# VectorE's order in a fused vision-transformer layer: the residual sum and statistics ahead of k's rounding, and the normalisation ahead of k's second and third parts

## The chip, the cores and the metric

The program runs on one core of one Trainium2 chip. The metric is the device time of one execution in microseconds. The kernel before took 1729.32 us (median of 3 runs, 1728.31 to 1733.75).

## The reference, cut to what matters

64 images are cut into 196 tokens of 768 numbers each and go through one layer of attention with low-rank q, k and v and a rotation of half of q and k, and one feed-forward layer with weights reduced to their signs.

```python
h = patches(x) @ W                                   # 64 x 196 x 256
xn = layernorm(h)
q, k, v = low_rank(xn)                               # 16 heads, 8 plain and 8 rotated numbers each for q and k
y = softmax(mask(q @ k.T * scale)) @ v
h = h + y @ Wc                                       # the residual sum
z = layernorm(h)                                     # statistics and normalisation
out = h + gelu(z @ binarize(w1).T + b1) @ binarize(w2).T + b2
```

## The kernel before, in words

The 64 images are worked through in 32 chunks of two images (392 tokens, four tiles of 98 tokens each). Five engines run five separate programs, one instruction after the other, and meet only in semaphores. Each program is a `body(c)` that is written out for the first and last chunks and is otherwise a loop. There is no scheduler: the order on each engine is the order of the code.

In `body(c)` an engine works on several chunks at once. Chunk c is in attention, chunk n = c + 1 gets its q, k and v, chunk m = c + 2 gets its tokens, chunk b = c - 1 gets its output projection, residual sum, second layer norm and the first half of the feed-forward layer, and chunk c - 2 gets the second half of it.

On TensorE (PE) a body is: 24 score fills for the row maxima (`scores`, L644, L648 and L653), with the second feed-forward product (L772) in between; q and k of the next chunk (L602); tokens (L556); the transposed scores and the weighting with v (L686, L703, L722, L725); the output projection of chunk b in two halves, one into a bank of `dense` and one into a bank of `far` (`project_out`, L741); tokens again; v's first part (L619); the turn of the normalised chunk b (`turn_ffn`, L578); the rest of v for the first image; the turn of the tokens (L567); the first feed-forward product (`ffn_up`, L759); v for the second image; and then the next body's score fills. Fill 0 waits for `stack_loaded`, which is the DMAs that bring all parts of q and k. Fill f from 4 on waits for row maximum f - 3 to be done, since four banks are in use.

On VectorE (DVE) a body is: 24 row maxima (`row_max`, L1132); small work for the mask's guard rows; the final sum of chunk c - 2; the division of y; the rotation of q and k (L1160 to L1169); then the part that the change touches; then statistics of the next tokens (L1072), and the split of the gelu's output into a high and a low part (`split_g`, L1214 and L1217).

q and k (four rows of 128 x 392 numbers, two for q, which is side 0, and two for k, which is side 1) are kept as three bf16 parts each, so that their product has nearly fp32 precision. For each side DVE runs four instructions: `split_qk` rounds the rotated half (L1178, a cast; ScalarE has rounded the plain half) and subtracts the first part from the number (L1181), `middle_part` rounds the rest (L1186), and `last_part` subtracts again (L1191).

The three parts of k are not used by PE where they stand. SyncE's program (SP) stores each part to `parts_kept` in HBM (`store_part`, L441), and when the store has landed loads it back in another layout into `k_stack` (`load_rows`, L451): three times for the first part, two times for the second, once for the third. SP's queue is in order as well. For k it is: store part 0, store part 1, three loads of part 0, store part 2, two loads of part 1, one load of part 2, and then one small load of three guard rows into `q_stack` (L470). The loads and that last one raise `stack_loaded`.

For chunk b, DVE adds the projection to the kept h in two halves (`residual`, L1117, waits for `proj_done`), takes statistics (L1072, L1079) and adds epsilon (L1084). GpSimd (POOL) raises that to the power -1/2 (`power`, L1324), and DVE normalises (`normalise`, L1093, waits for `rstd_done`). PE's `turn_ffn` waits for it, ScalarE rounds the result (L926), and DVE takes the low part (`split_turned`, L1107, waits for ScalarE). `ffn_up` waits for that low part.

Of the kernel before, what the change touches and what calls it, by code (L numbers as in the profile page):

```python
# [242 lines left out]
def there(chunk):  # L243

    return not isinstance(chunk, int) or chunk >= 0
# [7 lines left out]
def run_chunks(nc, ctx, sb, w):  # L253
# [813 lines left out]
    def _(dve):  # L1067
        SWAP = [p ^ 16 for p in range(32)]

        def stats_of(i, h, tiles):  # L1070
            for t in tiles:
                dve.bn_stats(stats[i][:, t, :], h[:, t, :]).then_inc(stats_done[i].sem, 1)  # L1072
# [48 lines left out]
        def row_max(c, f):  # L1121
            image, r = divmod(f, 12)
            dve.wait_ge(fill_done.sem, fill_done.count(c, f + 1))
            if f == 0:
                if there(c - 1):
                    dve.wait_ge(max_turned.sem, max_turned.all(c - 1))
            if r < 4:
                half, heads, queries, keys = 0, slice(4 * r, 4 * r + 4), LOW, LOW
            else:
                half, heads, queries, keys = 1, slice(2 * (r - 4), 2 * (r - 4) + 2), HIGH, T  # L1130
            count = heads.stop - heads.start
            dve.tensor_reduce(negmax[0:queries, half, heads, image],  # L1132
                              max_banks[f % 4][0:queries, 0:count * keys].rearrange("q (h k) -> q h k", h=count),
                              AX.X, ALU.max, negate=True).then_inc(max_done.sem, 1)

        def split_guard(c):
            dve.wait_ge(max_turned.sem, max_turned.all(c))
            if there(c - 1):
                dve.wait_ge(guard_loaded.sem, guard_loaded.all(c - 1))
            src = value_bank[0:HEADS * PER, 0:T]  # L1140
            dve.tensor_copy(guard[:, 0, :], src).then_inc(guard_split.sem, 1)
            dve.wait_ge(guard_split.sem, guard_split.count(c, 1))
            dve.tensor_tensor(guard_rest[:, :], src, guard[:, 0, :], ALU.subtract).then_inc(guard_rest_done.sem, 1)
            dve.wait_ge(guard_rest_done.sem, guard_rest_done.count(c, 1))
            dve.tensor_copy(guard[:, 1, :], guard_rest[:, :]).then_inc(guard_split.sem, 1)
            dve.wait_ge(guard_split.sem, guard_split.count(c, 2))
            dve.tensor_tensor(guard[:, 2, :], guard_rest[:, :], guard[:, 1, :], ALU.subtract).then_inc(guard_split.sem, 1)

            dve.wait_ge(guard_split.sem, guard_split.count(c, 3))
            dve.memset(guard_rest[0:1, 0:1], 0.0).then_inc(guard_rest_done.sem, 1)  # L1150

        def swap(n, side):

            ready = known(dve, qk_ready.count(n, 2 * side + 2))
            summed = known(dve, rope_done.all(n - 1)) if side == 0 and there(n - 1) else None
            dve.wait_ge(const_done.sem, CONSTS)
            dve.wait_ge(qk_ready.sem, ready)
            if summed is not None:
                dve.wait_ge(rope_done.sem, summed)
            dve.stream_shuffle(turned[:, side, :], qk[:, 2 * side + 1, :], SWAP).then_inc(swapped_done.sem, 1)  # L1160

        def times_tables(n, side):
            dve.wait_ge(swapped_done.sem, swapped_done.count(n, side + 1))
            dve.tensor_tensor(qk[:, 2 * side + 1, :], qk[:, 2 * side + 1, :], w["cos"][:, :], ALU.mult).then_inc(times_done.sem, 1)
            dve.tensor_tensor(turned[:, side, :], turned[:, side, :], w["sin"][:, :], ALU.mult).then_inc(times_done.sem, 1)

        def rotate(n, side):
            dve.wait_ge(times_done.sem, times_done.count(n, 2 * side + 2))
            dve.tensor_tensor(qk[:, 2 * side + 1, :], qk[:, 2 * side + 1, :], turned[:, side, :], ALU.add).then_inc(rope_done.sem, 1)  # L1169

        def split_qk(n, side):

            at = slice(2 * side, 2 * side + 2)
            dve.wait_ge(rope_done.sem, rope_done.count(n, side + 1))
            if side == 0:
                if there(n - 1):
                    dve.wait_ge(stack_loaded.sem, stack_loaded.all(n - 1))
            dve.tensor_copy(part[0][:, 2 * side + 1, :], qk[:, 2 * side + 1, :]).then_inc(part0_done.sem, 1)  # L1178
            dve.wait_ge(plain_done.sem, plain_done.count(n, side + 1))
            dve.wait_ge(part0_done.sem, part0_done.count(n, side + 1))  # L1180
            dve.tensor_tensor(qk[:, at, :], qk[:, at, :], part[0][:, at, :], ALU.subtract).then_inc(rest_done.sem, 1)  # L1181

        def middle_part(n, side):
            at = slice(2 * side, 2 * side + 2)
            dve.wait_ge(rest_done.sem, rest_done.count(n, side + 1))
            dve.tensor_copy(part[1][:, at, :], qk[:, at, :]).then_inc(part1_done.sem, 1)  # L1186

        def last_part(n, side):
            at = slice(2 * side, 2 * side + 2)
            dve.wait_ge(part1_done.sem, part1_done.count(n, side + 1))  # L1190
            dve.tensor_tensor(part[2][:, at, :], qk[:, at, :], part[1][:, at, :], ALU.subtract).then_inc(part2_done.sem, 1)  # L1191

        def invert(c):
            dve.wait_ge(sums_loaded.sem, sums_loaded.all(c))
            dve.reciprocal(sums[:, :], sums[:, :]).then_inc(recip_done.sem, 1)

        def divide(c):
            dve.wait_ge(y_loaded.sem, y_loaded.all(c))
            dve.wait_ge(den_loaded.sem, den_loaded.all(c))
            dve.tensor_tensor(y[:, :, :], y[:, :, :], den[:, :, :], ALU.mult).then_inc(y_done.sem, 1)  # L1200
            dve.wait_ge(y_done.sem, y_done.all(c))
            if there(c - 1):
                dve.wait_ge(proj_done.sem, proj_done.all(c - 1))
            dve.tensor_copy(y_hi[:, :, :], y[:, :, :]).then_inc(y_hi_done.sem, 1)
            dve.wait_ge(y_hi_done.sem, y_hi_done.all(c))
            dve.tensor_tensor(y_lo[:, :, :], y[:, :, :], seen(y_hi[:, :, :]), ALU.subtract).then_inc(y_lo_done.sem, 1)
# [12 lines left out]
        def finish(b):  # L1219
            for u in range(2):  # L1220
                dve.wait_ge(down_turned.sem, down_turned.count(b, u + 1))
                at = slice(2 * u, 2 * u + 2)
                dve.tensor_tensor(h1[:, at, :].rearrange("q t d -> q (t d)"), dense[u][0:Q, 0:2 * D],
                                  h1[:, at, :].rearrange("q t d -> q (t d)"), ALU.add).then_inc(out_ready.sem, 1)

        def body(c, attend=True, front=True, tok=True, prefetch=True, ffn=True, late=True):
            n, m, b = c + 1, c + 2, c - 1
            if attend:
                for f in range(FILLS):
                    row_max(c, f)  # L1230
                    if ffn and f == INVERT_AT:
                        invert(b)
                split_guard(c)
            elif ffn:
                invert(b)
            if late:
                finish(c - 2)
            if ffn:
                divide(b)
            if front:  # L1240
                swap(n, 0)
                swap(n, 1)
                times_tables(n, 0)
                times_tables(n, 1)
            if front:
                rotate(n, 0)
                split_qk(n, 0)
                middle_part(n, 0)
                last_part(n, 0)
                rotate(n, 1)  # L1250
                split_qk(n, 1)
            if ffn:
                residual(b)
                stats_of(1, h1, range(TILES))
                moments_of(1, b)
            if front:
                middle_part(n, 1)
            if ffn:
                normalise(b)
            if front:  # L1260
                last_part(n, 1)
            if ffn:
                split_turned(1, b)
            if tok:
                dve.wait_ge(h_ready.sem, h_ready.all(m))
                stats_of(0, h_new, range(TILES))
                moments_of(0, m)
            if ffn:
                split_g(b, 0)
            if tok:  # L1270
                shift_front(m)
            if ffn:
                for pair in range(2, KH, 2):
                    split_g(b, pair)
# [171 lines left out]
```

## Time and profile before

| | |
|---|---|
| median of 3 runs | 1729.32 us |
| the profiled execution's own time | 1725.83 us |
| its span, first to last instruction | 1724.1 us |
| granted TensorE clock, mean | 0.973 |
| busy PE / DVE / ACT / POOL | 91% / 84% / 60% / 40% |
| DMA packets | 231.02 MB, mean 134 GB/s |

The profile is of one execution. The span is 1.7 us shorter than the time of that execution. A busy PE is a PE with matmuls in flight, so two engines here, PE and DVE, are nearly always at work, and shares alone don't tell which of them holds up the other. The idle times of a few tenths of a microsecond in the rows below, and what ended them, tell that. In the rows, a number in brackets with an arrow is how long the engine sat idle before the instruction, and what it had waited for.

### The profile page before, as it was taken

To read this page: it belongs to the slowest core of one execution; us is meant where nothing else is said; L and a number is where in the kernel's file an instruction comes from. 1 tells how busy PE (TensorE), PEld (TensorE's weight loads), DVE (VectorE), ACT (ScalarE), POOL (GpSimd) and SP (SyncE) were. 2 spreads that over 40 slices of the span, in tenths; PEclk is the share of its full clock that TensorE was granted. 3 is DMA by queue.
4 is the path that set the end of the run, shared out by engine and by line. 5 is a ranking of instruction groups with operands and counts; after the bars stand their busy time and mean duration, and the time that the engine had idled before them with its cause. 6 is when DMAs were issued, how large, how long until landed. Compare 5 with 4: busy or idle time off the path is not lost.

```text
span 1724.1 us, 47459 instructions
## 1 busy us (share of the span) xinstructions
PE 1568.0 (91%) x15168; PEld 1421.5 (82%) x15168; DVE 1454.2 (84%) x3114; ACT 1037.8 (60%) x2171; POOL 681.4 (40%) x725
## 2 busy tenths in 40 slices
PE   6657999999999999999999999999999999999774
PEld 6646888888888888888988888888988888888764
DVE  4556899899898998998989988998899889999833
ACT  0234676667666766666666766676667666766441
POOL 2233543444334534444345444543454444432220
PEclk9878999999999999999999999999999999999986
DMA  5234455544444555444445555444445454444311
GB/s 212 85 110 126 128 154 155 159 137 133 134 132 129 151 155 158 140 137 133 137 122 151 155 154 150 134 128 144 123 142 154 152 155 133 129 120 126 111 31 37
DMA packets 128020, 231.02 MB, mean 134 GB/s; under 512 B 31905, under 2 KB 110339, under 8 KB 116867
## 3 DMA queue, kind: packets, MB, share of 16 engines
q1 hardware_dynamic: 127974, 230.42, 44.2%
q8 instruction: 27, 0.44, 0.1%
q14 instruction: 19, 0.16, 0.0%
HBM read 150.42 MB, written 65.07 MB: 125 GB/s over the span
## 4 chain that ended last, share of the span: by engine, by line
PE 50%; DVE 19%; issue 15%; POOL 4%; ACT 4%; DMA 3%; DVEq 1%; SPq 1%; ACTq 0%; POOLq 0%
PE dense L772 9%; PE dense L556 8%; PE score L602 3%; DVE g_hi L1214 3%; PE near L602 3%; DVE g_lo L1217 3%; PE score L653 3%; PE value_bank L722 2%; PE far L653 2%; PE score L619 2%; PE dense L741 2%; DMA g<-shares 2%; PE far L741 2%; DVE qk L1169 2%; POOL e_near L1352 2%
## 5 line engine op out<-in xcount | busy, mean ns | idle before, releaser
L1346 POOL TENSOR_SCALAR_AFFINE_SELECT e_far<-e_far 128x512 f32<-128x512 f32 x256 | 199.3, 778 | 366.3 <-ACT e_far L956 365.3
L1331 POOL TENSOR_TENSOR x_lo<-x_raw,x_hi 128x1176 fp32r<-128x1176 f32 x62 | 165.9, 2698 | 203.2 <-ACT x_hi L887 203.2
L1324 POOL TENSOR_TENSOR rstd<-shifted,minus_half 98x4 f32<-98x4 f32 x64 | 75.0, 1172 | 394.4 <-DVE shifted L1084 394.4
L956 ACT ACTIVATE e_far<-far 128x392 f32<-128x392 f32 x352 | 165.9, 499 | 86.6 <-PE far L686 86.4
L1132 DVE TENSOR_REDUCE negmax<-score 116x2 f32<-116x392 f32 (+1 forms) x384 | 188.8, 524 | 20.8 <-PE score L653 10.9
L772 PE MATMUL dense<-g_hi,sign 128*128 128x392 f32 x512 | 194.5, 380 | 0.2
L1132 DVE TENSOR_REDUCE negmax<-far 116x2 f32<-116x392 f32 (+1 forms) x384 | 187.5, 527 | 5.5 <-PE far L648 5.3
L1352 POOL TENSOR_SCALAR_AFFINE_SELECT e_near<-e_near 68x272 f32<-68x272 f32 x256 | 188.3, 736 | 0.0
L772 PE MATMUL dense<-g_lo,sign 128*128 128x392 f32 x512 | 174.5, 341 | 0.0
L556 PE MATMUL dense<-x_hi,tok_hi 128*128 128x392 f32 x384 | 137.2, 357 | 9.7 <-PEq L101 9.7
L1217 DVE TENSOR_TENSOR g_lo<-g,g_hi 128x392 fp32r<-128x392 f32 x256 | 132.3, 556 | 0.0
L556 PE MATMUL dense<-x_hi,tok_lo 128*128 128x392 f32 x384 | 131.6, 343 | 0.0
L556 PE MATMUL dense<-x_lo,tok_hi 128*128 128x392 f32 x384 | 131.5, 343 | 0.0
L966 ACT ACTIVATE xn<-dense,b,alpha 128x392 f32<-128x392 f32 x64 | 43.1, 673 | 126.8 <-PE dense L772 126.8
L686 PE MATMUL far<-q_stack,k_stack 99*128 99x196 bf16 x704 | 104.4, 253 | 7.3 <-DMA q_stack<-guard 3.0
L1169 DVE TENSOR_TENSOR qk<-qk,turned 128x392 f32<-128x392 f32 x64 | 106.7, 1667 | 0.0
L960 ACT ACTIVATE e_near<-near 68x272 f32<-68x272 f32 x256 | 101.6, 397 | 6.7 <-PE near L703 6.7
L1072 DVE BATCH_NORM_STATS2 stats<-h_new 98x6 f32<-98x256 f32 x128 | 45.0, 414 | 62.6 <-ACT h_new L901 62.6
L772 PEld LDWEIGHTS dense<-g_hi,sign 128*128 128x128 f32 x512 | 96.6, 189 | 0.9 <-ACT g L985 0.9
L893 ACT COPY h_turned<-dense 128x392 f32<-128x392 f32 x64 | 31.3, 489 | 109.1 <-PE dense L556 109.1
L772 PEld LDWEIGHTS dense<-g_lo,sign 128*128 128x128 f32 x512 | 96.9, 189 | 0.0
L985 ACT ACTIVATE g<-far,b,alpha 128x392 f32<-128x392 f32 x128 | 83.8, 676 | 19.7 <-DVE g_lo L1217 11.0
(190 smaller groups left out, 5021.2 us busy)
## 6 DMA issues: line engine op xcount, KB each, us to landing
x_raw<-x_in SPq DMA_DIRECT2D x32, 1176.0 KB, 6.2
parts_kept<-part SPq DMA_DIRECT2D x192, 196.0 KB, 2.4
q_stack<-parts_kept SPq DMA_DIRECT2D x192, 196.0 KB
k_stack<-parts_kept SPq DMA_DIRECT2D x192, 196.0 KB
h_kept<-h_new SPq DMA_DIRECT2D x32, 392.0 KB
g<-o_sums SPq DMA_DIRECT2D x256, 49.0 KB, 2.2
g<-shares SPq DMA_DIRECT2D x128, 98.0 KB
h_now<-h_kept SPq DMA_DIRECT2D x32, 392.0 KB
```

What stands on the lines that cost most here:

```text
L556: mm = pe.matmul(dense[kd][:, 0:N], b[:, k, kd * P:(kd + 1) * P], a[:, k, :], start=(i == 0), stop=(i == len(steps) - 1))
L602: mm = pe.matmul(qk_banks[m % 2][:, 0:N], a[:, k, m * P:(m + 1) * P], b[:, k, :], start=(i == 0), stop=(i == len(steps) - 1))
L686: mm = pe.matmul(far_banks[unit % 3][:, j * T:(j + 1) * T], k_stack[0:ROWS + GUARD, h, at:at + P], q_stack[0:ROWS + GUARD, h, at:at + T], ...
L772: mm = pe.matmul(dense[k][:, 0:N], w["sign2"][:, m, k * P:(k + 1) * P], a[:, m, :], start=(m == 0 and a is g_hi), stop=(m == KH - 1 and a ...
L956: act.activation(e_far[:, i % E_SLOTS, 2 * pair:2 * pair + 2, :].rearrange("k h q -> k (h q)"), far_banks[(2 * i + pair) % 3][:, 0:2 * T], ...
L960: act.activation(e_near[0:KEYS[1], i % E_SLOTS, :, :].rearrange("k h q -> k (h q)"), near[0:KEYS[1], 0:4 * KEYS[1]], ACT.Exp).then_inc(exp ...
L1132: dve.tensor_reduce(negmax[0:queries, half, heads, image], max_banks[f % 4][0:queries, 0:count * keys].rearrange("q (h k) -> q h k", h=count),
L1169: dve.tensor_tensor(qk[:, 2 * side + 1, :], qk[:, 2 * side + 1, :], turned[:, side, :], ALU.add).then_inc(rope_done.sem, 1)
L1217: dve.tensor_tensor(g_lo[:, m, :], g[:, m % G_SLOTS, :], seen(g_hi[:, m, :]), ALU.subtract).then_inc(g_lo_done.sem, 1)
L1331: pool.tensor_tensor(x_lo[:, at, :], x_raw[:, at, :], seen(x_hi[:, at, :]), ALU.subtract).then_inc(x_lo_done.sem, 1)
L1346: pool.affine_select(out=tile, in_=tile, compare_op=ALU.is_ge, fill=0.0, base=0, pattern=[[0, 4], [1, P]], channel_multiplier=-1).then_inc ...
L1352: pool.affine_select(out=tile, in_=tile, compare_op=ALU.is_ge, fill=0.0, base=0, pattern=[[0, 4], [1, KEYS[1]]], channel_multiplier=-1).th ...
```

## The change

In `body` on VectorE alone, three groups of instructions change places. The rounding of k's first part and the subtraction behind it (`split_qk(n, 1)`) go behind the residual sum and the statistics of chunk b. The rounding of k's second part (`middle_part(n, 1)`) goes behind the normalisation of chunk b. Nothing is added or taken away, and the programs of the other four engines are the same.

```diff
                 rotate(n, 1)
-                split_qk(n, 1)
             if ffn:
                 residual(b)
                 stats_of(1, h1, range(TILES))
                 moments_of(1, b)
             if front:
-                middle_part(n, 1)
+                split_qk(n, 1)
             if ffn:
                 normalise(b)
             if front:
+                middle_part(n, 1)
                 last_part(n, 1)
             if ffn:
                 split_turned(1, b)
```

VectorE's row in the loop's body before, from k's rotation (L1169) to the first low part of the normalised chunk (L1107):

```order
L1169 TENSOR_TENSOR qk<-qk,turned 128x392
L1178 CAST part<-qk 128x392
L1181 TENSOR_TENSOR qk<-qk,part 128x784
L1117 TENSOR_TENSOR h<-dense,h_now 98x512
L1117 TENSOR_TENSOR h<-far,h_now 98x512
L1072 BN_STATS stats<-h 98x6 x4
L1079 BN_AGGR moments<-stats 98x2 x4
L1084 TENSOR_SCALAR shifted<-moments 98x4
L1186 CAST part<-qk 128x784
L1093 TENSOR_SCALAR xn<-h,moments,rstd 98x256 x4
L1191 TENSOR_TENSOR part<-qk,part 128x784
L1107 TENSOR_TENSOR xn_lo<-value_bank,xn_hi 128x392
```

The same place with the change:

```order
L1169 TENSOR_TENSOR qk<-qk,turned 128x392
L1117 TENSOR_TENSOR h<-dense,h_now 98x512
L1117 TENSOR_TENSOR h<-far,h_now 98x512
L1072 BN_STATS stats<-h 98x6 x4
L1079 BN_AGGR moments<-stats 98x2 x4
L1084 TENSOR_SCALAR shifted<-moments 98x4
L1178 CAST part<-qk 128x392
L1181 TENSOR_TENSOR qk<-qk,part 128x784
L1093 TENSOR_SCALAR xn<-h,moments,rstd 98x256 x4
L1186 CAST part<-qk 128x784
L1191 TENSOR_TENSOR part<-qk,part 128x784
L1107 TENSOR_TENSOR xn_lo<-value_bank,xn_hi 128x392
```

The cast and the subtraction of k's first part moved from in front of the two residual sums to the place between L1084 and L1093, and the cast of the second part from there to behind L1093. This holds in the 30 bodies in which there is both a chunk n and a chunk b (c = 1 to 30).

## Rows read from the trace of the kernel before

**Rows 1.** Timeline of DVE in one chunk: start us, us, instruction.

```profile
819.51 0.68 DVE L1178 CAST part<-qk 128x392 bf16<-128x392 f32 x1
...
822.41 0.68 DVE L1117 TENSOR_TENSOR h<-far,h_now 98x512 f32<-98x512 f32 x1
...
824.93 0.56 DVE L1186 CAST part<-qk 128x784 bf16<-128x784 f32 x1
826.39 1.38 DVE L1093 TENSOR_SCALAR xn<-h,moments,rstd 98x256 f32<-98x256 f32 x4 [0.90 <-POOL rstd L1324]
827.69 0.97 DVE L1191 TENSOR_TENSOR part<-qk,part 128x784 bf16<-128x784 f32 x1
828.94 0.57 DVE L1107 TENSOR_TENSOR xn_lo<-value_bank,xn_hi 128x392 fp32r<-128x392 f32 x1 [0.28 <-ACT xn_hi L926]
```

**Rows 2.** Timeline of PE in the same chunk.

```profile
822.09 0.28 PE L741 MATMUL far<-wc_lo,y_hi 128*98 128x256 f32 x1
...
827.70 0.28 PE L619 MATMUL score<-wv_lo,xn_hi 128*128 128x256 f32 x1
827.83 0.56 PE L578 MATMUL value_bank<-ident,xn 98*128 98x98 f32 x4
...
830.08 0.42 PE L759 MATMUL far<-xn_hi,sign 128*128 128x392 f32 x1
...
837.27 0.30 PE L644 MATMUL score<-mask_bf,ident_bf 80*80 80x320 bf16 x1
...
839.70 0.78 PE L653 MATMUL score<-k_stack,q_stack 128*116 128x196 bf16 x4 [0.29 <-DVE negmax L1132]
```

**Rows 3.** Timeline of SP's DMA issues in the same chunk.

```profile
825.57 0.37 SPq L441 DMA_DIRECT2D parts_kept<-part  x1
...
827.04 1.78 SPq L451 DMA_DIRECT2D k_stack<-parts_kept  x3
828.98 0.46 SPq L441 DMA_DIRECT2D parts_kept<-part  x1
829.54 1.12 SPq L451 DMA_DIRECT2D k_stack<-parts_kept  x2
...
832.41 0.48 SPq L451 DMA_DIRECT2D k_stack<-parts_kept  x1
832.94 0.46 SPq L470 DMA_DIRECT2D q_stack<-no_guard  x1
```

**Rows 4.** Timelines of SP and PE where PE waits for the stack, first two chunks.

```profile
96.78 0.45 SPq L470 DMA_DIRECT2D q_stack<-no_guard  x1
...
100.29 0.46 PE L644 MATMUL score<-mask_bf,ident_bf 80*80 80x320 bf16 x1 [13.90 <-DMA q_stack<-no_guard]
...
148.25 0.46 SPq L470 DMA_DIRECT2D q_stack<-no_guard  x1
...
151.48 0.49 PE L644 MATMUL score<-mask_bf,ident_bf 80*80 80x320 bf16 x1 [6.99 <-DMA q_stack<-no_guard]
```

**Rows 5.** Timeline of POOL's power (and of DVE beside the second) at three places.

```profile
825.19 1.17 POOL L1324 TENSOR_TENSOR rstd<-shifted,minus_half 98x4 f32<-98x4 f32 x1 [3.01 <-DVE shifted L1084]
...
194.62 2.28 POOL L1324 TENSOR_TENSOR rstd<-shifted,minus_half 98x4 f32<-98x4 f32 x1 [6.72 <-DVE shifted L1084]
...
195.00 1.03 DVE L1217 TENSOR_TENSOR g_lo<-g,g_hi 128x392 fp32r<-128x392 f32 x2
...
1698.43 1.01 POOL L1324 TENSOR_TENSOR rstd<-shifted,minus_half 98x4 f32<-98x4 f32 x1 [39.85 <-DVE shifted L1084]
```

**Rows 6.** Timeline of DVE, k's split with nothing beside it, first chunk.

```profile
82.69 0.36 DVE L1178 CAST part<-qk 128x392 bf16<-128x392 f32 x1
83.16 0.98 DVE L1181 TENSOR_TENSOR qk<-qk,part 128x784 f32<-128x784 f32 x1
```

**Rows 7.** Timeline of PE and DVE in the last chunk, DVE waiting for the projection.

```profile
1695.42 0.28 PE L741 MATMUL far<-wc_lo,y_hi 128*98 128x256 f32 x1
1695.74 0.69 DVE L1117 TENSOR_TENSOR h<-far,h_now 98x512 f32<-98x512 f32 x1 [1.11 <-PE far L741]
```

## The prediction, made before the changed kernel had run

> **What bounds the kernel now.** I read the page first: PE is busy 91% and DVE 84% of the span, so either can be the bound, and the question is what ends last in the stretch that changes. So I took the timelines of one steady chunk, engine by engine, and looked for starts that fall together.
>
> DVE rounds k's first part from 819.51 and starts the second residual sum at 822.41 [rows 1]. PE's last projection matmul ends at 822.09 + 0.28 = 822.37 [rows 2]. In the last chunk, where DVE really waits for it, the sum starts 1695.74 - (1695.42 + 0.28) = 0.04 us behind that end [rows 7], and 822.37 + 0.04 = 822.41. So the sum starts already at the first moment at which it can. What DVE does ahead of it is free.
>
> From there a chain runs: statistics, POOL's power, normalisation (826.39 + 1.38 = 827.77), and PE's turn L578 at 827.83 [rows 1, 2]. The matmul ahead of that turn started at 827.70, and matmuls of its kind follow each other by some 0.12, so PE waits next to nothing for the chain, and the chain has next to no slack. The reader is to see here that the two are level.
>
> The third line is k's. DVE's parts go over SP to HBM and back, and PE's first score fill, at 837.27, wants them all. The last of these DMAs is issued at 832.94 [rows 3]. Where PE demonstrably waited for it, the fill came 151.48 - 148.25 = 3.23 and 100.29 - 96.78 = 3.51 us behind the issue [rows 4]. I take their mean, 3.37: in the steady chunk the stack is there at 836.31, 0.96 us before PE wants it. Behind the fills PE waits another 0.29 for DVE's first row maximum, at 839.70 [rows 2]. So the first fill could start as late as 837.27 + 0.29 = 837.56 at no cost, and k's line has 1.25 us to give.
>
> **The change part by part.** Nothing is added, so all of it is order. The sums are made against the profiled execution's 1725.83 us (span 1724.1); the median of the runs is 3.5 higher.
>
> *The residual sum and statistics go ahead of k's first part.* They stay where they are, at 822.41, because PE sets that. DVE now idles ahead of them in place of the cast and the subtraction. Gain 0; if the modelled end of PE is off, 0 to 0.1 us each way.
>
> *k's first part goes between the statistics and the normalisation.* Before, the cast L1186 stood there at 824.93, and then DVE idled 0.90 for POOL's power [rows 1]. Now L1178 starts at 824.93. With nothing beside it, L1181 starts 83.16 - 82.69 = 0.47 behind L1178 and takes 0.98 [rows 6], so it runs from 825.40 to 826.38. POOL is through with its masks by then. An instruction that waits for nothing starts 0.08 before the end of the one before it (L1191 at 827.69, L1093 ends at 827.77 [rows 1]), so the normalisation starts at 826.30 if the power is there. The power started at 825.19 and took 1.17 beside the cast of 0.56; alone it takes 1.01 [rows 5]. The shorter cast ends at 825.29, so I take 1.01, and the power ends at 826.20. The idle time was just wide enough for the split. The normalisation comes 0.09 earlier, and PE can use at most the 827.83 - 827.70 - 0.12 = 0.01 that it waits. I count 0; ends are -0.09 per chunk, if the rows' starts hide more of a wait than I see, and +0.89 (rival 2).
>
> *The low part of the normalised chunk is a little late.* `middle_part` starts at 827.60 (826.30 + 1.38 - 0.08), and L1191 0.60 later (its cast of 0.56 and a gap), 828.20 to 829.17. L1107 can start at 829.09, where it started at 828.94: 0.15 late. With it `ffn_up` (830.08 before) and all PE work up to the fills slip by 0.15. The 0.29 at 839.70 takes that up. Cost 0; were that cover gone, 0.15 per chunk, 4.5 us.
>
> *k's second part is late, and SP's queue with it.* This is the term of the forecast. The cast L1186 now ends at 827.60 + 0.56 = 828.16, where it ended at 825.49. Its store was issued 0.08 later (825.57 [rows 3]), so now at 828.24. Queued behind that store on SP are the three loads of part 0, which were held back until part 0 had landed, the store of part 2, and everything after. Part 0's store (now about 825.4) has landed by 828.2 with the page's 2.4 us. So:
> - three loads of part 0 at 828.24 + 0.56 = 828.80 (829.54 - 828.98)
> - store of part 2 at +1.94 (828.98 - 827.04) = 830.74, where it was issued at 828.98; DVE has had the part since 829.17
> - load of part 2 at +3.43 (832.41 - 828.98) = 834.17
> - the guard rows' load at +0.53 (832.94 - 832.41) = 834.70
> - PE's first fill at +3.37 = 838.07.
>
> Against the 837.56 that costs nothing that is 0.51 us late. Behind the fills PE is then the engine that sets the pace, so this goes into the period. In 30 bodies: 30 x 0.51 = 15.3 us.
>
> Two of the steps are unsure. The 3.43 from the store of part 2 to its load is its landing behind three loads of 196 KB; the store of part 1 now stands close before those loads, which adds 0 to 0.4 (its own time in the queue). If nothing is queued ahead, the page's median landing of 2.4 holds instead, 1.03 less. The last step has 3.23 and 3.51. Per chunk, all favourable: 0.51 - 1.03 - 0.14, below 0, so no loss. All unfavourable: 0.51 + 0.4 + 0.14 = 1.05, so 31.5 us. I take the measured 3.43, since the pattern in front of the store is the same as before: three loads and then it.
>
> Here the trace is to be set against a rule. The guard rows' load moves 36.8 KB, and PE waited 3.23 us for it [rows 4]. The Trainium skill (DMA: Bandwidth & Descriptors, section Anatomy of one DMA, a fit for DMAs issued from GpSimd) puts a DMA at about 2.0 us fixed and its bytes at 436 GB/s. By that it would be 2.1 us for the load and 2.5 for the store of part 2, an estimate of 835.9 for the first fill, and no loss at all. The trace does not agree with the rule for transfers behind others in one queue, and I go by the rows; rival 1 is what would happen if the rows were not typical.
>
> **The rivals.**
>
> *1. The stack is still in time (not slower).* Place: SP's queue from 830.74 on. If the store of part 2 lands in 2.4 us, not 3.43, and the last load in 3.23, the first fill can start at 836.90, ahead of 837.56. This decides from 0.51 us saved on. Then the period is as before, or up to 0.09 shorter by the earlier normalisation: 1726.6 to 1729.3, say 1728. For it: the page's median landing. Against it: 828.98 to 832.41, measured in just this place.
>
> *2. POOL's power is shut out by k's split.* At 194.62 the power took 2.28 us, not 1.01, and it ended 0.87 us behind the end of DVE's pair of subtractions (195.00 + 1.03 = 196.03) [rows 5]. So DVE instructions in a row can hold POOL off until the last has ended. Now such a pair stands right there. The power would end at 826.38 + 0.87 = 827.25, the normalisation start at 827.28, 0.89 later than before. PE, the feed-forward product, DVE's splits and the row maxima would all follow, and k's second part would be 0.98 later, so its 0.51 becomes 0.60. Per chunk 1.49, 44.7 us: 1774. For it: that row. Against it: in the steady chunk the power got in behind a cast (1.17 us), and now there is a gap of 0.11 between the cast's end and L1181, near the moment at which POOL asks.
>
> The Trainium skill (SBUF — State Buffer, section Who interferes with whom) has it that the two engines share a port pair, that a cast or a subtraction with both inputs in SBUF takes it, and that the second to issue is blocked until the first is through. The long power agrees with that rule.
>
> *3. The move gains, since it takes DVE's cast and subtraction out of the time of POOL's masks.* The cast took 0.68 at 819.51 and takes 0.36 alone [rows 1, 6]. But the time that DVE wins there is idle time in front of 822.41, and PE's turn has no more than 0.01 to gain. At 0.09 per chunk it would be 2.7 us, under what can be measured.
>
> **How the numbers follow.** Forecast (k's second part late by 0.2 to 1.05 us per chunk at the fills): 60%, 1729.32 + 15.3 = 1744.6; its own range is 1735 to 1761. Rival 1: 22%, at 1728. Rival 2: 11%, at 1774. The rest, 7%, is split between a gain that I don't see and a mixture of delays. About 0.3%, 5 us, is what a measurement can tell here from no change. Of rival 1 nearly all is within that: same 20%, faster 5%, slower 75%. The range leaves out rival 2 and a little on either side: 1727 to 1762.
>
> **What would show it.** In the changed profile PE's L644 (fill 0) waits for the guard rows' load in nearly every chunk, some 0.5 us each, where it hardly did. SP's store of part 2 is issued 1.8 us later beside the normalisation, about 4.4 us behind its start. Idle time of DVE appears ahead of the residual sums, and the 0.90 ahead of L1093 is gone, with the power near 1.01. If the power is at 2 us or more, rival 2 holds. If fill 0 never waits and the row maximum still holds up L653 at its 0.29, rival 1 holds. A period that grows with neither wait would make all of it wrong.

## The result, and the profile with the change

| | before | with the change |
|---|---|---|
| median of 6 runs, us | 1732.54 (1728.31 to 1735.17) | 1751.99 (1748.82 to 1758.25) |
| ratio, 95% interval | | 1.0118 [1.0096, 1.0141] |
| the profiled execution / its span, us | 1725.83 / 1724.1 | 1748.82 / 1747.1 |
| granted TensorE clock, mean | 0.973 | 0.971 |

The kernel is slower by 1.2%, 19.5 us by the medians and 23.0 us by the two profiled executions. 1744.6 was predicted, with 1727 to 1762 as the range.

PE's longest row of waits with the change, from 250 to 1600 us (what waits, for what: us in all, how many waits, the longest), with two rows of DVE's waits behind it:

```profile
PE score L644 <- DMA q_stack<-no_guard: 37.2, 28, 2.6
...
DVE h L1117 <- PE dense L741: 31.8, 25, 1.5
DVE h L1117 <- PE far L741: 18.6, 26, 0.7
```

In the kernel before, the same view of the same stretch has no row in which PE waits at L644. It has these two, which the changed kernel has not:

```profile
PE score L653 <- DVE negmax L1132: 7.3, 25, 0.3
PE value_bank L578 <- DVE xn L1093: 7.5, 8, 1.0
```

So PE, which at the fills had waited for nothing but a small 0.3 us ahead of L653, now stands at fill 0 in every chunk, on average 1.3 us, until the guard rows' load has landed. The idle time in front of DVE's residual sums is the other new thing. Both were named beforehand as what would show the forecast. What lies behind fill 0 is told by the timelines of one steady chunk, the one whose second residual sum starts at 487.88. Its rows on DVE and POOL (start us, us, instruction, idle time before it in brackets) answer to [rows 1, 5]:

```profile
487.88 0.69 DVE L1117 TENSOR_TENSOR h<-far,h_now 98x512 f32<-98x512 f32 x1 [0.73 <-PE far L741]
...
490.41 0.36 DVE L1178 CAST part<-qk 128x392 bf16<-128x392 f32 x1
490.87 0.98 DVE L1181 TENSOR_TENSOR qk<-qk,part 128x784 f32<-128x784 f32 x1
491.76 1.38 DVE L1093 TENSOR_SCALAR xn<-h,moments,rstd 98x256 f32<-98x256 f32 x4
493.06 0.56 DVE L1186 CAST part<-qk 128x784 bf16<-128x784 f32 x1
...
490.67 1.01 POOL L1324 TENSOR_TENSOR rstd<-shifted,minus_half 98x4 f32<-98x4 f32 x1 [3.87 <-DVE shifted L1084]
```

And on SP and PE, answering to [rows 2, 3]:

```profile
493.69 0.37 SPq L441 DMA_DIRECT2D parts_kept<-part  x1
494.27 1.77 SPq L451 DMA_DIRECT2D k_stack<-parts_kept  x3
496.20 0.46 SPq L441 DMA_DIRECT2D parts_kept<-part  x1
...
500.18 0.48 SPq L451 DMA_DIRECT2D k_stack<-parts_kept  x1
500.71 0.46 SPq L470 DMA_DIRECT2D q_stack<-no_guard  x1
...
504.27 0.33 PE L644 MATMUL score<-mask_bf,ident_bf 80*80 80x320 bf16 x1 [1.24 <-DMA q_stack<-no_guard]
...
506.26 0.50 PE L653 MATMUL score<-k_stack,q_stack 128*116 128x196 bf16 x4
```

Counted from the second residual sum (k's first, second and third parts are 0, 1 and 2 here), in the chunk of [rows 1 to 3] and in this one:

| us behind the second residual sum | before | predicted | with the change |
|---|---|---|---|
| normalisation starts (L1093) | 3.98 | 3.89 | 3.88 |
| part 1's cast ends (L1186) | 3.08 | 5.75 | 5.74 |
| part 1's store issued | 3.16 | 5.83 | 5.81 |
| part 0's loads | 4.63 | 6.39 | 6.39 |
| part 2's store | 6.57 | 8.33 | 8.32 |
| part 2's last load | 10.00 | 11.76 | 12.30 |
| guard rows' load | 10.53 | 12.29 | 12.83 |
| fill 0 starts (L644) | 14.86 | 15.66 | 16.39 |
| L653 starts | 17.29 | 17.80 | 18.38 |

Down to part 2's store the steps are as computed, to 0.02 us or less. From there each is later than computed.

The period is where the steps come together. The second residual sums at the start of the steady stretch and at its end are, before and then with the change:

```profile
331.76 0.68 DVE L1117 TENSOR_TENSOR h<-far,h_now 98x512 f32<-98x512 f32 x1
1606.71 0.68 DVE L1117 TENSOR_TENSOR h<-far,h_now 98x512 f32<-98x512 f32 x1
```

```profile
338.80 0.69 DVE L1117 TENSOR_TENSOR h<-far,h_now 98x512 f32<-98x512 f32 x1 [0.71 <-PE far L741]
...
1626.67 0.68 DVE L1117 TENSOR_TENSOR h<-far,h_now 98x512 f32<-98x512 f32 x1
```

26 periods lie between: (1606.71 - 331.76) / 26 = 49.04 us before, (1626.67 - 338.80) / 26 = 49.53 with the change. The steady part has cost 12.9 us, 0.50 in each of 26, 7.0 had come before it, and 3.0 came behind it, 23.0 together.

### The profile page after: what moved, and what is told of

Same layout as the page of the kernel before. It is cut to its first block, busy times and chain, and to the rows that moved or that the text cites. A ratio compares the mean times of both kernels' runs of the same rounds, so it can differ in the third digit from the quotient of the medians.

```text
span 1747.1 us, 47459 instructions
## 1 busy us (share of the span) xinstructions
PE 1564.6 (90%) x15168; PEld 1422.7 (81%) x15168; DVE 1438.2 (82%) x3114; ACT 1042.5 (60%) x2171; POOL 659.6 (38%) x725
## 4 chain that ended last, share of the span: by engine, by line
PE 47%; DMA 16%; issue 13%; DVE 9%; SPq 6%; POOL 3%; ACT 2%; DVEq 0%; ACTq 0%; POOLq 0%
PE dense L772 11%; DMA parts_kept<-part 8%; DMA q_stack<-no_guard 6%; PE dense L556 5%; SPq L451 5%; PE score L602 4%; PE near L602 3%; PE score L653 2%; PE far L653 2%; PE dense L741 2%; PE far L741 2%; PE value_bank L722 2%; DVE xn L1093 2%; POOL e_near L1352 2%; PE far L686 2%
## 5 line engine op out<-in xcount | busy, mean ns | idle before, releaser
L1346 POOL TENSOR_SCALAR_AFFINE_SELECT e_far<-e_far 128x512 f32<-128x512 f32 x256 | 203.4, 795 | 386.7 <-ACT e_far L956 385.9
L1324 POOL TENSOR_TENSOR rstd<-shifted,minus_half 98x4 f32<-98x4 f32 x64 | 69.9, 1092 | 409.2 <-DVE shifted L1084 409.2
L1352 POOL TENSOR_SCALAR_AFFINE_SELECT e_near<-e_near 68x272 f32<-68x272 f32 x256 | 167.2, 653 | 0.0
L1169 DVE TENSOR_TENSOR qk<-qk,turned 128x392 f32<-128x392 f32 x64 | 103.0, 1609 | 0.0
L644 PE MATMUL score<-mask_bf,ident_bf 80*80 80x320 bf16 x128 | 40.3, 320 | 66.4 <-DMA q_stack<-no_guard 64.4
```

The lines of the kernel that those rows point to most:

```text
L1346: pool.affine_select(out=tile, in_=tile, compare_op=ALU.is_ge, fill=0.0, base=0, pattern=[[0, 4], [1, P]], channel_multiplier=-1).then_inc ...
L1352: pool.affine_select(out=tile, in_=tile, compare_op=ALU.is_ge, fill=0.0, base=0, pattern=[[0, 4], [1, KEYS[1]]], channel_multiplier=-1).th ...
```

## The experiments

**The theories.** A, which the forecast rested on: the loss is k's tail, that is, part 1's cast behind the normalisation delays the store of part 2 and the loads on SP, and PE waits at fill 0; the residual sum gains nothing. B: the loss is the idle time of DVE that now stands ahead of the residual sum; k's split no longer fills it and is then done when DVE is needed elsewhere. Where an expectation names a further theory, it says what that is. Each edit is against the kernel before or the changed kernel, as its line says. All ratios are to the kernel before, on the same chip.

### Only k's split moved

Against the kernel before: `split_qk` goes behind the statistics, `middle_part` stays ahead of the normalisation.

```diff
                 rotate(n, 1)
-                split_qk(n, 1)
             if ffn:
                 residual(b)
                 stats_of(1, h1, range(TILES))
                 moments_of(1, b)
             if front:
+                split_qk(n, 1)
                 middle_part(n, 1)
```

> Only k's first rounding moves behind the statistics; the second part's cast stays ahead of the normalisation. Theory A (SP's queue): the cast of part 2 ends at about +4.6 us behind the second residual sum where the changed kernel has +5.7, the store of part 2's remainder comes from L1191 at about +6.8, near the +6.6 to +7.3 of the kernel before, so fill 0 waits for the stack hardly or not at all. Instead the normalisation starts about 0.5 us late, since 0.6 of casting stands in its way, and PE's turn L578 waits for it. Ratio 1.004 to 1.010, L644 waiting under 5 us in total. Theory B (the loss is VectorE's idle time ahead of the residual sums, in whatever form): that idle time is the same as in the changed kernel, so 1.010 to 1.014.

Measured: 1729.46 us, 0.9994 [0.9983, 1.0005]. PE's waits from 250 to 1600 us:

```profile
PE value_bank L578 <- DVE xn L1093: 9.5, 27, 0.4
PE score L653 <- DVE negmax L1132: 6.0, 21, 0.3
PE score L644 <- DMA q_stack<-no_guard: 2.2, 2, 1.5
```

The timeline of DVE in one chunk (its second residual sum at 483.56):

```profile
483.56 0.69 DVE L1117 TENSOR_TENSOR h<-far,h_now 98x512 f32<-98x512 f32 x1 [0.72 <-PE far L741]
486.09 0.35 DVE L1178 CAST part<-qk 128x392 bf16<-128x392 f32 x1
486.55 0.98 DVE L1181 TENSOR_TENSOR qk<-qk,part 128x784 f32<-128x784 f32 x1
487.56 0.57 DVE L1186 CAST part<-qk 128x784 bf16<-128x784 f32 x1
488.04 1.38 DVE L1093 TENSOR_SCALAR xn<-h,moments,rstd 98x256 f32<-98x256 f32 x4
```

The idle time ahead of the residual sum is the same as in the changed kernel, and nothing is lost, so theory B falls. Fill 0 hardly waits, as A has it, but A's ratio of 1.004 to 1.010 was missed as well. The normalisation is 488.04 - 483.56 = 4.48 behind the sum, 0.5 later than before, and PE waits for it in all 27 chunks. Most single periods are indeed 0.5 longer than most of the kernel before, about 49.45 against 48.95. But six of the 26 are near 48.71, 0.6 shorter than the longer kind of period of the kernel before (49.33), and the mean is up by only 0.16 (49.20). The profiled execution is the longest of the twelve (1734.55), so this mean is rather high. Something gave back the 0.5. That was the first sign that the split had cost something in its old place; the section on the prediction tells what.

### Only the second part moved

Against the kernel before: `split_qk` stays ahead of the residual sum, `middle_part` goes behind the normalisation.

```diff
             if ffn:
                 residual(b)
                 stats_of(1, h1, range(TILES))
                 moments_of(1, b)
-            if front:
-                middle_part(n, 1)
-            if ffn:
                 normalise(b)
             if front:
+                middle_part(n, 1)
                 last_part(n, 1)
```

> Only the second part's cast moves, behind the normalisation; the split of k's first part stays ahead of the residual sums. Theory A: the whole stack wait of the changed kernel is there (L644 waits 1 to 1.5 us per chunk, about 40 us in total over the profile), since the cast ends at the same +5.7; and the chunks in which the residual sum comes 0.37 late in the kernel before keep that. Ratio 1.012 to 1.018. Theory B: no idle time of VectorE ahead of the residual sums, so no loss: 0.998 to 1.003.

Measured: 1745.04 us, 1.0092 [1.0079, 1.0105], most of the loss of the whole change. The waits:

```profile
PE score L644 <- DMA q_stack<-no_guard: 29.3, 27, 2.1
```

PE waits at fill 0 in every chunk, 1.1 us on average, although DVE's order ahead of the residual is untouched. The second part is what makes the stack late, as A says, and B, which expected 0.998 to 1.003, falls again. The ratio is below the 1.012 to 1.018 that A expected.

### The guard rows' load early

Against the changed kernel, in SP's `load_stack`; DVE's order is that of the change.

```diff
                 for i in range(3):
                     load_rows(n, 0, i)
+                sp.dma_start(q_stack[ROWS:ROWS + GUARD, :, :], no_guard).then_inc(stack_loaded.sem, 16)
...
-                sp.dma_start(q_stack[ROWS:ROWS + GUARD, :, :], no_guard).then_inc(stack_loaded.sem, 16)
```

> The changed kernel with one line of SyncE's program moved: the guard rows' load is issued behind q's loads and no longer last. Theory A: the last landing is then that of part 2's load, issued at +12.2 us and landed 2.5 to 3.0 later, +14.7 to +15.2, against +16.1 now; fill 0 waits 0 to 0.4 us where it waited 1.4. Nearly all of the loss is back: ratio 0.997 to 1.003. Theory B: SyncE's order is no part of it, 1.010 to 1.014.

Measured: 1710.20 us, 0.9875 [0.9860, 0.9891], faster than the kernel before by 1.3%. PE's row of the same view, and SP's rows of one chunk:

```profile
PE score L644 <- DMA k_stack<-parts_kept: 1.8, 3, 0.7
...
475.07 0.46 SPq L465 DMA_DIRECT2D q_stack<-no_guard  x1
476.97 3.31 SPq L441 DMA_DIRECT2D parts_kept<-part  x2
480.38 1.78 SPq L451 DMA_DIRECT2D k_stack<-parts_kept  x3
482.32 0.46 SPq L441 DMA_DIRECT2D parts_kept<-part  x1
482.88 3.79 SPq L451 DMA_DIRECT2D k_stack<-parts_kept  x3
```

With the last, small load out of the tail, k's last load is the end of it, and fill 0 waits 3 times instead of 28. 37.2 us of waits became 1.8, and nothing of DVE was touched, as A has it. The time went beyond what A had expected, which was no more than the loss given back. The period is 48.73, 0.31 below that of the kernel before. So DVE's new order seems to gain once the stack is in time; the experiment with VectorE's order of before, below, tests that.

### The guard rows' load early, and the stores ahead of the loads

Against the experiment just told: k's three stores are issued ahead of all six loads.

```diff
-                for i in range(3):
-                    store_part(n, 1, i)
-                    if i > 0:
-                        load_rows(n, 1, i - 1)
-                load_rows(n, 1, 2)
+                for i in range(3):
+                    store_part(n, 1, i)
+                for i in range(3):
+                    load_rows(n, 1, i)
```

> The changed kernel with SyncE's program in another order: the guard rows' load behind q's loads, and k's three stores ahead of its six loads. Theory A: part 2 is stored at about +6.9 and loaded at about +10.5, everything has landed by +13.5, over 1 us before PE wants it, so fill 0 never waits. What the move of VectorE's instructions gains is then seen by itself: the power at 1.01 us, the normalisation 0.09 earlier, and no chunk with a late residual sum (8 of 25 have one of 0.37 before). Ratio 0.994 to 0.998. Theory B: 1.010 to 1.014.

Measured: 1706.24 us, 0.9866 [0.9852, 0.9881]. SP and then PE in one chunk (second residual sum at 471.23):

```profile
472.29 0.46 SPq L465 DMA_DIRECT2D q_stack<-no_guard  x1
474.18 4.23 SPq L441 DMA_DIRECT2D parts_kept<-part  x3
478.51 3.68 SPq L451 DMA_DIRECT2D k_stack<-parts_kept  x6
...
486.24 0.33 PE L643 MATMUL score<-mask_bf,ident_bf 80*80 80x320 bf16 x1
...
488.46 0.78 PE L652 MATMUL score<-k_stack,q_stack 128*116 128x196 bf16 x4
```

In this chunk fill 0 is 15.01 behind the residual sum and does not wait (lines here are one lower: L643 is fill 0, L652 the first score product behind the fills). The period is 48.45 in the mean: single ones are near 48.15 or 48.89, where the kernel before has 48.95 or 49.33. The ratio is below the 0.994 to 0.998 that A expected: here too the move of VectorE's instructions gained more than had been thought. The interval overlaps that of the experiment before it, so the order of stores and loads has no gain of its own that could be told. This kernel was run again:

> e4 once more, beside e5 and e6 on one chip: 0.985 to 0.988 by either theory; it is there for the ratio to e5 and e6.

Measured: 1710.76 us, 0.9881 [0.9861, 0.9900], period 48.49.

### The same on SP, with VectorE's order of before

Against the kernel before: the guard rows' load early and k's stores ahead of its loads, as in the fourth experiment, and nothing else.

> VectorE's order as in the kernel before, SyncE's order as in e4 (guard rows' load behind q's loads, k's stores ahead of its loads). Theory A (SyncE's queue binds in the changed kernel and not in the kernel before): the steady period stays at the 49.05 us of the kernel before, since fill 0 did not wait there; only the first two or three chunks, where it did, get a few us back. Ratio 0.995 to 0.999, and the distance to e4 is what the move of VectorE's instructions is worth by itself: about 0.3 to 0.5 us per chunk, from the chunks in which the residual sum stood behind k's split. Theory C (all of e4's gain is SyncE's order, the move is worth nothing): 0.985 to 0.988, as e4.

Measured: 1726.63 us, 0.9964 [0.9951, 0.9977]. Its period is 49.03, that of the kernel before; of the 3.2 us less in its span (1720.9), 2.5 are there already at the first residual sum (181.50 us, before 183.96). In the kernel before the stack was not the limit, so an earlier stack brings nothing in the steady part, and the reading by which SP's edit alone had won falls. Beside it, under the same order of SP and on the same chip, stands the kernel run again above: 0.9881. The two intervals do not touch. The change on VectorE is worth some 0.8% (0.9881 / 0.9964) where the stack is in time, and costs 1.2% where it is not.

### The stores ahead of the loads, the guard rows' load last

Against the changed kernel, the same edit of `load_stack` as in the fourth experiment, without moving the guard rows' load.

> The changed kernel with only k's three stores ahead of its six loads; the guard rows' load stays last. By Theory A the store of part 2 is issued at about +6.9 and its load at about +10.4 in place of +12.2, the guard rows' at +10.9, landed by +14.4: in time without the guard rows being moved. Ratio 0.985 to 0.992. If the guard rows' load itself was the matter, this stays at 1.00 or above.

Measured: 1723.37 us, 0.9949 [0.9931, 0.9966]. SP and PE in one chunk:

```profile
478.15 4.22 SPq L441 DMA_DIRECT2D parts_kept<-part  x3
482.47 3.67 SPq L451 DMA_DIRECT2D k_stack<-parts_kept  x6
486.18 0.46 SPq L469 DMA_DIRECT2D q_stack<-no_guard  x1
...
491.24 0.33 PE L643 MATMUL score<-mask_bf,ident_bf 80*80 80x320 bf16 x1 [0.90 <-DMA q_stack<-no_guard]
```

This missed what was expected. The last DMA is issued 486.18 - 475.20 = 10.98 behind the residual sum, 1.85 sooner than with the change, but PE starts 491.24 - 486.18 = 5.06 us after its issue, where it was 504.27 - 500.71 = 3.56 with the change. In this stretch PE still waited 24.9 us at fill 0, in 27 chunks. The expectation took the issue for the thing that had to be sooner; with six loads of 196 KB issued right ahead of it, the small load waits for them. The DMA packets in the trace show it: the last packet of these seven loads ends at 489.72, 3.54 behind the small load's issue, and with the change at 502.85, 2.14 behind it. Beside the fourth kernel run again, which has the small load early and was measured on the same chip at 0.9881, its place at the end costs 0.7%.

## Why the prediction came out as it did

The forecast was the right case and close in size, 1744.6 against 1751.99. Its sum, 30 x 0.51, hid errors that go both ways.

*"What DVE does ahead of it is free": wrong.* This is the step that failed in kind. It was read from one chunk, whose residual sum starts 0.04 behind PE's last projection matmul. The neighbour chunks are not all like it. These are PE and DVE of the kernel before in the chunk whose sum starts at 479.33:

```profile
477.89 0.28 PE L741 MATMUL far<-wc_lo,y_hi 128*98 128x256 f32 x1
```

```profile
475.24 1.37 DVE L1169 TENSOR_TENSOR qk<-qk,turned 128x392 f32<-128x392 f32 x1
476.64 1.06 DVE L1178 CAST part<-qk 128x392 bf16<-128x392 f32 x1
477.80 1.00 DVE L1181 TENSOR_TENSOR qk<-qk,part 128x784 f32<-128x784 f32 x1
478.73 0.68 DVE L1117 TENSOR_TENSOR h<-dense,h_now 98x512 f32<-98x512 f32 x1
479.33 0.68 DVE L1117 TENSOR_TENSOR h<-far,h_now 98x512 f32<-98x512 f32 x1
```

PE's last matmul ends at 477.89 + 0.28 = 478.17, and the second sum could have started at 478.21. It starts at 479.33, 1.12 later, since the cast and the subtraction of k's first part stand ahead of it and run until 478.80. Of the 26 sums that end the steady periods, 7 are 1.15 to 1.17 behind PE's end. The last is 3.12 behind it, and the others nearly all 0.04 to 0.06. The periods that end at the 7 are 49.33, nearly all the others 48.95. PE's attention had come 0.75 us early in them, and DVE made 0.37 us late of it.

With the change the sum starts 0.04 behind PE in all but two: 0.26 in one, and 1.64 in the last. The 1.12 taken away in 7 chunks of 26 is 7 x 1.12 / 26 = 0.3 us per chunk. The means agree: with the change, q's products (L602) start 0.80 later behind the residual sum, and the next residual sum only 0.50. The experiment with only the split moved shows the same: normalisation 0.5 late, mean period only 0.16 longer.

What the two courses differ in stands in PE's rows. These are L722 in the chunk that ends at 479.33, and then in the next one, which has the usual course:

```profile
474.04 0.54 PE L722 MATMUL value_bank<-e_far,values 128*32 128x196 f32 x8
```

```profile
522.30 0.54 PE L722 MATMUL score<-e_far,values 128*32 128x196 f32 x8 [0.47 <-POOL e_near L1352]
524.09 0.54 PE L722 MATMUL value_bank<-e_far,values 128*32 128x196 f32 x8 [0.56 <-POOL e_near L1352]
```

In the usual course PE waits 1.03 us at L722 for POOL's masks of the attention weights, in the early one 0.19, and this holds in each of the 7 and in each of the 17 of 48.95. So POOL's masks are on the path of PE, and k's split stood beside them. POOL's masks run beside the cast at 476.64:

```profile
476.15 0.75 POOL L1352 TENSOR_SCALAR_AFFINE_SELECT e_near<-e_near 68x272 f32<-68x272 f32 x1
476.85 0.63 POOL L1346 TENSOR_SCALAR_AFFINE_SELECT e_far<-e_far 128x512 f32<-128x512 f32 x1
```

The cast takes 0.36 alone [rows 6], 0.68 at 819.51 [rows 1] and 1.06 at 476.64. The subtraction behind it takes 0.98 alone, and 1.59 in the chunk of [rows 1], at 820.29, again beside masks. The Trainium skill (SBUF — State Buffer, section Who interferes with whom) has it that a cast can take the port pair that VectorE shares with GpSimd, and that the engine that issues second is blocked until the other's instruction is done. That the two get longer beside POOL's masks agrees with that rule; no run here took the masks away to prove it.

With the stack in time, the new order of VectorE pays by both courses. Between the fifth experiment (old order) and the fourth kernel run again (new order), the usual period goes from 48.97 to 48.89 and the early one from 49.34 and more to 48.15, and the early course comes 12 times in 26 instead of 3. The means are 49.03 and 48.49. Rival 3 had named the masks, but put the gain aside with "idle time in front of 822.41" and priced it at 0.09 per chunk; here it is 0.54. The same timeline of a few more chunks would have shown the late sums.

*The split fits in DVE's idle 0.90: right.* The power took 1.01 at 490.67, the normalisation started at 3.88 against 3.89 computed. Rival 2, the power shut out by the split, is ruled out: the power took 2.28 in no chunk at this place. The low part of the normalised chunk was computed to slip by 0.15; L759 slipped by 0.13 in the mean, so that step holds too.

*The order of k's stores and loads on SP: right as far as part 2's store,* all to 0.02 us.

*Part 2's landing behind three loads, 3.43: 0.5 too small.* Before, it was 832.41 - 828.98 = 3.43 [rows 3]. With the change it is 500.18 - 496.20 = 3.98, and 3.97 in the mean of the steady chunks, up from 3.47 before. The text had "0 to 0.4" for part 1's store right ahead and then took 0. That the close store is the cause is argued and not shown.

*Guard rows to fill, 3.37: 0.2 too small.* In the chunk shown 3.56, in the mean 3.60. [Rows 4] held 3.23 and 3.51, both from the first chunks, and their mean was taken for the steady ones. The landings in the trace split the 3.56: the last one of the stack is at 504.06, 3.35 behind the issue, and PE starts 0.21 behind that. In the kernel before, the last landing in the chunk of [rows 3] is at 836.26, where 836.31 had been computed, so the slack of about 1 us was read rightly.

*Fill 0 may start up to 0.29 late at no cost: too small, twice.* L653 started 839.70 - 837.27 = 2.43 behind fill 0 [rows 2], and with the change 506.26 - 504.27 = 1.99. So the cover there was 0.44. The idle time in brackets, 0.29, had been taken for it, but that starts at a modelled end; start against start would have shown the 0.44. And behind fill 4 PE had waited a second time for row maxima: L653's four matmuls took 0.78 at 839.70 [rows 2], and with the change 0.50 at 506.26. So L653 came 1.14 late in the mean, but q's products, behind the remaining fills, 0.80, that is 0.3 less. "x4 0.78" stood in the prediction's own row, and it was not asked why a group of four small matmuls took so long.

*30 equal bodies: the first and the last were dearer.* The 3 periods behind the first residual sum cost 6.6 us, not 1.5. There the kernel before was itself at the stack's limit, as this row of it shows, so the delay had no slack to use:

```profile
248.72 0.33 PE L644 MATMUL score<-mask_bf,ident_bf 80*80 80x320 bf16 x1 [0.20 <-DMA q_stack<-no_guard]
```

That is not all of it: the three cost 2.8, 0.2 and 3.6. In the first and the third of them the loads of part 0 came 8.04 and 7.66 behind the residual sum, not 6.39, and PE waited 2.6 at fill 0. Why part 0 landed so late there stays open. The end, from 1606.71 in the kernel before on, cost 3.0 where 0.51 was counted. It is the same wait, longer: fill 0 of the last body stands for 2.90 us, and in the kernel before it did not wait.

```profile
1645.35 0.33 PE L644 MATMUL score<-mask_bf,ident_bf 80*80 80x320 bf16 x1 [2.90 <-DMA q_stack<-no_guard]
```

In a line, per steady chunk, by the chunk shown and the means: 0.51 predicted, plus 0.54 (landing), plus 0.19 (last step), less 0.15 (the larger cover at L653), less 0.3 (the second wait used up), less 0.3 (the residual sum in time) is 0.49, and 0.50 was measured. That the size met the forecast is luck: misses of over 0.7 us each way cancel. Of the profile's 23.0 us against the predicted 15.3, the 7.7 over come from the first bodies (6.6 against 1.5) and the end (3.0 against 0.5).

What stays open: what decides in which chunks POOL's masks hold up PE, and so how often the early course comes. It came in 7 of 26 steady chunks before, in 5 with the change, in 4 in the third experiment, in 3 in the fifth, and in 14 and 12 in the two runs of the fourth kernel. The runs show that there are two courses, what each costs under either order, and which wait makes the difference, not what decides between them.

## What to carry to other kernels

Before calling an engine's work ahead of a wait free, read the same two rows, the releasing end and the start, in many chunks: a steady kernel may go back and forth between two courses, and here a quarter of the chunks contradicted the one that was looked at. A reorder that is worth something can come out as a loss through a neighbouring queue: when a step of one engine is moved back, the stores and loads behind it move with it, and the last and smallest transfer may be the one to take out of the tail. Test the move with that queue relieved, and the relief alone: the two together (-1.2%) were here neither's own result (+1.2%, -0.4%).

## What the runs showed of the hardware

The time of a small load depends on what is issued ahead of it in its queue. The guard rows' load (36.8 KB) reached PE 3.56 us after its issue where one load of 196 KB had been issued 0.5 us ahead of it and the five others 3.4 us ahead and more, and 5.06 us after it behind six such loads issued back to back. The rule of the Trainium skill (DMA: Bandwidth & Descriptors, section Anatomy of one DMA), a fixed part of about 2.0 us and the bytes at 436 GB/s, is a fit for DMAs issued from GpSimd, and these are issued from SP. It would give an estimate of 2.1 us for this load in both places; neither measurement is near it, so it doesn't serve for a load at the end of such a row.

POOL's power, one instruction of 98x4, took 1.01, 1.17 and 2.28 us at three places with different work of DVE beside it [rows 5]. With k's split beside it, it was 1.01: it started 0.20 before DVE's subtraction at 490.87 and was not slowed by it.
